# Exact scores of two heads side by side in row tiles, PSUM's banks regrouped, and TensorE's order found by a search

### What is the reference?

```python
# x: (4, 2048, 256), 16 heads of 16 columns
xn = layernorm(x)
# first half ("causal"): softmax over the lower triangle
scores = q @ k.T * hd ** -0.5
att = softmax(where(tril, scores, -inf))
shaped = beta * att + alpha * Id - gamma * MC
y1 = shaped @ xn_heads
# second half ("class"): tokens are split in two classes by a similarity,
# and a token attends to the tokens of its own class and to 5 register tokens
l = where(key_mask, (q * scale) @ k.T, -inf)
y2 = softmax(l) @ v           # both masks for the register tokens
out = x + y1 + (y2 @ W_proj + b_proj)
```

### Which lines change?

The six products of a head now lie in the 64 rows of its own half: three of them with the masks and the maximum in a first part (`MAIN_ROWS`), three in a second part (`REST_ROWS`). The scores of two heads are four matmuls in two row tiles, two for each head, accumulated; one exponential reads both heads (two banks). The masks on the diagonal are added in row tiles as well. PSUM is now two pairs of score banks, three single slots and the output bank; an item takes two slots, and each is reduced by an instruction of its own. The register items take two accumulated matmuls for each head. The order is no longer made by rules of thumb but by a beam search over a model of the engines.

```diff
+SRING = 4
+SLOTS = 3
...
-ROWS = HALF + MAX_ROW + 2
+MAIN_ROWS = MAX_ROW + 2
+REST_ROWS = MASK_ROW
...
-    at = HALF * (par if first < 3 else 1 - par) + D * (first % 3)
+    at = HALF * par + D * (first % 3)
...
-def by_parity(ap, par):
-
-    return ap.rearrange("p (a two) t -> p two a t", two=2)[:, par, :, :]
+def of_part(ap, part):
+
+    return ap.rearrange("p (a two) t -> p two a t", two=2)[:, part, :, :]
+
+
+def part_of_run(run):
+
+    return run[0] // 3
...
-                sp.dma_start(by_parity(dst[run_rows(par, run), :, :], par),
+                sp.dma_start(of_part(dst[run_rows(par, run), :, :], part_of_run(run)),
...
-JOB_BANKS = [x % 2 if x < JOBS.index(("mean",)) else x % 3 for x in range(len(JOBS))]
+JOB_BANKS = [x % (SRING - 1 if x < JOBS.index(("mean",)) else SRING) for x in range(len(JOBS))]
...
+FULL, ROWS_TILED, COLS_TILED = 0, 1, 2
+SWITCH, DRAIN, RELEASE = 0.105, 0.17, 0.05
+LOADING, TURNING, STORING = 12.0, 7.5, 2.3
+WIDTH_OF_SEARCH = 24
...
+    def matmuls(self, tiling, us, *ready):
+        self.tensor = max((self.tensor + (SWITCH if tiling != self.tiling else 0.0),) + ready) + us
+        self.tiling = tiling
+        return self.tensor + DRAIN
+    def on_vector(self, ready, us):
+        self.vector = max(self.vector, ready + 0.04) + us
+        return self.vector + 0.08
+    def on_scalar(self, ready, us):
+        self.scalar = max(self.scalar, ready + 0.06) + us
+        return self.scalar + 0.11
...
+    def take_slots(self, kind, rest, tiling, tensor_us, vector_us, *ready, count=1):
+        self.emit(kind, self.k, *rest)
+        places = [(self.k + x) % SLOTS for x in range(count)]
+        made = self.matmuls(tiling, tensor_us, *ready, *(self.slots[x] + RELEASE for x in places))
+        for x in places:
+            read = self.on_vector(made, vector_us)
+            self.slots = self.slots[:x] + (read,) + self.slots[x + 1:]
+        self.k += count
+        return read
...
+            read = pace.take_slots("item", rest, ROWS_TILED, w / 2400 + (0.12 if diag else 0.005), w / 960 + 0.075,
+                                   pace.loaded[units[u][0]], count=2)
+            if last:
+                pace.packed = pace.on_vector(read, 0.8)
...
+            pair = 2 * (pace.e % 2)
+            ready = [pace.banks[pair], pace.banks[pair + 1]]
...
+    def outlook(pace):
+
+        by_tensor = pace.tensor + main_left[pace.main] + tensor_left[pace.items]
+        by_vector = max(pace.vector, pace.tensor) + vector_left[pace.items]
+        return by_tensor + VECTOR_SHARE * by_vector
+
+    paces = [Pace()]
+    for _ in range(len(main) + len(stream)):
+        grown = []
+        for pace in paces:
+            if pace.main < len(main):
+                new = replace(pace)
+                if put_main(new):
+                    grown.append(new)
+            if pace.items < len(stream) and pace.main >= ITEMS_FROM:
+                new = replace(pace)
+                if put_item(new):
+                    grown.append(new)
+        best = {}
+        for pace in sorted(grown, key=outlook):
+            place = pace.main
+            if best.setdefault(place, 0) < 3:
+                best[place] += 1
+                best.setdefault("kept", []).append(pace)
+            if len(best.get("kept", ())) == WIDTH_OF_SEARCH:
+                break
+        paces = best["kept"]
+    pace = min(paces, key=lambda one: one.tensor)
...
-        slots = [ps(f"slot{s}", [P, 2, QB], F32) for s in range(2)]
+        slots = ps("slot", [P, SLOTS, QB], F32)
...
-                if kind in kind_slots and event[1] >= 2:
-                    pe.wait_ge(slot_used, event[1] - 1)
+                if kind in kind_slots and event[1] + (kind == "item") >= SLOTS:
+
+                    pe.wait_ge(slot_used, event[1] + (kind == "item") - SLOTS + 1)
...
-                        h = 2 * a + par
                         rows = slice(HALF * par, HALF * par + MAX_ROW)
-                        mm = nc.tensor.matmul(slots[k % 2][:, par, 0:w], qt[n % BUFS][rows, h, q0:q0 + P],
-                                              kt[n % BUFS][rows, h, kb * QB:kb * QB + w], start=True, stop=not diag)
+                        mm = nc.tensor.matmul(slots[:, (k + par) % SLOTS, 0:w], qt[n % BUFS][rows, 2 * a, q0:q0 + P],
+                                              kt[n % BUFS][rows, 2 * a, kb * QB:kb * QB + w],
+                                              start=True, stop=not diag)
+                        if not diag:
+                            mm.then_inc(slot_made, 1)
                     if diag:
-                        for par in range(2):
-                            mm = nc.tensor.matmul(slots[k % 2][:, par, w - 2 * P:w - P], const["ident_bf"][:, :],
-                                                  const["mask_max"][:, :], start=False, stop=True)
-                    mm.then_inc(slot_made, 1)
+                        for x in range(2):
+                            for par in range(2):
+                                rows = slice(HALF * par, HALF * (par + 1))
+                                mm = nc.tensor.matmul(slots[:, (k + par) % SLOTS, w - 2 * P:w - P],
+                                                      const["ident_halves"][rows, x, :], const["mask_max"][rows, x, :],
+                                                      start=False, stop=(x == 1))
+                                if x == 1:
+                                    mm.then_inc(slot_made, 1)
...
+                    for part in range(2):
+                        for h in range(HG):
+                            mm = nc.tensor.matmul(slots[32 * h:32 * h + 32, k % SLOTS, :],
+                                                  qr[:, (n % GPB) * HG // 2 + h // 2, part, h % 2, :],
+                                                  kt[n % BUFS][:, h // 2 * 2 + part, kb * QB:(kb + 1) * QB],
+                                                  start=(part == 0), stop=(part == 1))
...
-                    s, h = event[1:]
+                    s, a = event[1:]
                     u, j = steps[s]
                     n, i = units[u]
-                    e = exps_before[s] + h
-                    if e >= SRING:
-                        pe.wait_ge(exp_done, e - SRING + 1)
+                    e = exps_before[s] + a
+                    if e >= 2:
+                        pe.wait_ge(exp_done, e - 1)
                     else:
-                        pe.wait_ge(job_free[e], JOB_BANKS.count(e))
+                        for bank in (2 * e, 2 * e + 1):
+                            pe.wait_ge(job_free[bank], JOB_BANKS.count(bank))
+                    pair = score[:, 2 * (e % 2):2 * (e % 2) + 2, :]
                     if i == REG_UNIT:
                         pe.wait_ge(reg_rows_in, 32 * (n % GPB + 1))
                         for jj in range(TILES):
-                            for hh in range(HG):
-                                c = (jj * HG + hh) * 8
-                                mm = nc.tensor.matmul(score[:, e % SRING, c:c + 8],
-                                                      kt[n % BUFS][0:ROWS, hh, jj * P:(jj + 1) * P],
-                                                      qr_exp[0:ROWS, (n % GPB) * HG + hh, 0:8], start=True, stop=True)
+                            for aa in range(HG // 2):
+                                c = (jj * HG + 2 * aa) * 8
+                                for part in range(2):
+                                    rows = slice(0, HALF + (MAIN_ROWS, REST_ROWS)[part])
+                                    mm = nc.tensor.matmul(pair[:, 0, c:c + 16],
+                                                          kt[n % BUFS][rows, 2 * aa + part, jj * P:(jj + 1) * P],
+                                                          qr_exp[rows, (n % GPB) * HG // 2 + aa, part, :, 0:8],
+                                                          start=(part == 0), stop=(part == 1))
...
-                        mm = nc.tensor.matmul(score[:, e % SRING, lo:QB], kt[n % BUFS][0:ROWS, h, j * P:(j + 1) * P],
-                                              qt[n % BUFS][0:ROWS, h, i * QB + lo:(i + 1) * QB],
-                                              start=True, stop=not diag)
+                        for part in range(2):
+                            for par in range(2):
+                                rows = slice(HALF * par, HALF * par + (MAIN_ROWS, REST_ROWS)[part])
+                                mm = nc.tensor.matmul(pair[:, par, lo:QB],
+                                                      kt[n % BUFS][rows, 2 * a + part, j * P:(j + 1) * P],
+                                                      qt[n % BUFS][rows, 2 * a + part, i * QB + lo:(i + 1) * QB],
+                                                      start=(part == 0), stop=(part == 1 and not diag))
                         if diag:
-                            mm = nc.tensor.matmul(score[:, e % SRING, lo:lo + P], const["ident_bf"][:, :],
```

(141 more changed lines are left out.)

198 lines of the change are left out of this document (138 added, 60 removed).

### What does the profiler show before the change?

The page is one execution under the profiler, slowest core; times in us unless marked ns, Lnnn a source line. Parts: engine busy times, 40 slices in busy tenths (PEclk is TensorE's granted clock), DMA queues, the critical chain, the costliest instruction groups (busy, mean ns, idle before and its releaser), DMA issues.

```text
span 852.8 us, 13261 instructions; the slowest of 8 cores (848.2 to 852.8 us)
## 1 busy us (share of the span) xinstructions
PE 792.7 (93%) x5246; PEld 254.3 (30%) x5246; DVE 597.2 (70%) x751; ACT 518.6 (61%) x1023; POOL 61.3 (7%) x60
## 2 busy tenths in 40 slices
PE   5998789958799999999999999999999999999997
PEld 2363233522232332332322223222322223222333
DVE  3973066836668688788787987899788987897012
ACT  1243211313377777677787776777677776777883
POOL 0642000014300000000000000000000000000000
PEclk9999989987889999999999999999999999999999
DMA  7825800837570240510601500070000000000001
GB/s 203 286 100 112 148 1 1 135 81 168 130 134 1 48 66 1 87 32 1 118 1 23 96 1 2 2 116 2 2 1 2 1 2 2 1 1 1 3 16 35
DMA packets 26774, 46.09 MB, mean 54 GB/s; under 512 B 6392, under 2 KB 17152, under 8 KB 26392
## 3 DMA queue, kind: packets, MB, share of 16 engines
q1 hardware_dynamic: 26712, 45.25, 25.3%
HBM read 32.23 MB, written 10.51 MB: 50 GB/s over the span
## 4 chain that ended last, share of the span: by engine, by line
PE 69%; DVE 9%; ACT 6%; issue 3%; DMA 3%; SPq 1%; POOL 1%; ACTq 0%; DVEq 0%; POOLq 0%
PE att_score L1095 22%; PE att_o_ps L1123 21%; PE att_slot L1048 13%; DVE att_part_max L1277 6%; ACT prob L1207 4%; PE att_score L598 3%; PE att_score L581 2%; DMA ops_qt<-q_parts 1%; PE att_slot L1052 1%; PE att_slot L1170 1%; PE att_score L575 1%; PE att_slot L1160 1%; PE att_score L1099 1%; PE att_score L1086 1%; DMA q_parts<-prob 1%
## 5 line engine op out<-in xcount | busy, mean ns | idle before, releaser
L1277 DVE TENSOR_REDUCE att_part_max<-att_slot 128x2 f32<-128x1024 f32 (+1 forms) x416 | 474.8, 1180 | 122.0 <-PE att_slot L1048 76.5
L1207 ACT ACTIVATE prob<-att_score 128x512 f32<-128x512 f32 (+3 forms) x900 | 448.3, 554 | 150.2 <-PE att_score L1095 114.0
L1095 PE MATMUL att_score<-ops_qt,ops_kt 124*128 124x512 bf16 (+3 forms) x896 | 285.4, 365 | 4.8 <-ACT prob L1207 4.0
L1048 PE MATMUL att_slot<-ops_kt,ops_qt 58*128 58x512 bf16 (+1 forms) x832 | 159.5, 381 | 15.5 <-DVE att_part_max L1277 8.4
L1095 PEld LDWEIGHTS att_score<-ops_qt,ops_kt 124*128 124x128 bf16 x896 | 73.4, 97 | 238.1 <-ACT prob L1207 170.6
L1123 PE MATMUL att_o_ps<-prob,v_f 128*17 128x512 f32 x1024 | 134.5, 598 | 0.0
L1048 PEld LDWEIGHTS att_slot<-ops_kt,ops_qt 58*128 58x128 bf16 x832 | 39.7, 93 | 144.8 <-issue 76.5
L1123 PE MATMUL att_o_ps<-prob,v_a 128*17 128x512 f32 (+3 forms) x768 | 80.6, 491 | 0.0
L598 PE MATMUL att_score<-prob,w_f 128*128 128x512 f32 x48 | 30.6, 772 | 10.0 <-ACTq L625 10.0
L323 PE MATMUL cls_bank<-ops_kt,w_p 128*128 128x512 f32 x64 | 32.3, 660 | 7.9 <-DMA ops_kt<-in_x_t 6.9
L619 DVE TENSOR_TENSOR prob<-att_score,prob 128x512 f32<-128x512 f32 x24 | 16.6, 691 | 29.2 <-ACT prob L611 23.9
(11 more groups left out here) (153 smaller groups left out, 419.9 us busy)
## 6 DMA issues: line engine op xcount, KB each, us to landing
ops_kt<-in_x_t SPq DMA_DIRECT2D x16, 512.0 KB, 7.9
k_parts<-prob SPq DMA_DIRECT2D x32, 192.0 KB, 3.3
ops_kt<-k_parts SPq DMA_DIRECT2D x16, 384.0 KB
ops_kt<-k_parts SPq DMA_DIRECT2D x16, 256.0 KB
q_parts<-prob SPq DMA_DIRECT2D x16, 192.0 KB, 3.1
ops_qt<-q_parts SPq DMA_DIRECT2D x16, 192.0 KB
prob<-in_x_own SPq DMA_DIRECT2D x1, 2048.0 KB, 16.5
ops_kt<-k_parts SPq DMA_DIRECT2D x16, 128.0 KB
```

The lines of the kernel that those rows point to most:

```text
L1048: mm = nc.tensor.matmul(slots[k % 2][:, par, 0:w], qt[n % BUFS][rows, h, q0:q0 + P], kt[n % BUFS][rows, h, kb * QB:kb * QB + w], start=Tru ...
L1095: mm = nc.tensor.matmul(score[:, e % SRING, lo:QB], kt[n % BUFS][0:ROWS, h, j * P:(j + 1) * P], qt[n % BUFS][0:ROWS, h, i * QB + lo:(i + 1 ...
L1207: nc.scalar.activation(prob[:, s % PRING, h, lo:QB], score[:, e % SRING, lo:QB], ACT.Exp, scale=SCALE).then_inc(exp_done, 1)
L1277: nc.vector.tensor_reduce(maxima[:, :, a, t, kb:kb + 1], slots[k % 2][:, :, 0:w], AX.X, ALU.max)\
```

### How long did it take before?

| | before |
|---|---|
| median time | 855.61 us |
| span of the profiled execution (slowest core) | 852.8 us |
| TensorE (PE) busy | 792.7 us (93%) |
| VectorE (DVE) busy | 597.2 us (70%) |
| ScalarE (ACT) busy | 518.6 us (61%) |
| GpSimd (POOL) busy | 61.3 us (7%) |
| chain of work that ended last, by engine | PE 69%, DVE 9%, ACT 6% |
| item reductions, 128x1024, VectorE | x416, 474.8 us |
| exponentials, ScalarE | x900, 448.3 us |
| score matmuls, 124 rows | x896, 285.4 us |
| item matmuls, 58 rows | x832, 159.5 us |
| value matmuls, class (two instructions for each fp32 product) | x1024, 134.5 us |
| value matmuls, causal | x768, 80.6 us |
| 550 to 600 us: PE, DVE, ACT busy of 50 us | 49.86, 44.73, 37.68 |
| 700 to 750 us: PE, DVE, ACT busy of 50 us | 49.46, 40.07, 36.57 |
| 750 to 800 us: PE, DVE, ACT busy of 50 us | 48.75, 31.22, 37.74 |
| 800 to 853 us: PE, DVE, ACT busy of 53 us | 45.64, 9.06, 34.63 |

### What was predicted before the run?

TensorE's tiling changes bound the kernel before, VectorE becomes the nearer class-step limit after: 47 us class plus 24 us causal make 71, less some 5 for waits; 855.6 - 66 gives about 790 us, 8 times in 10 between 766 and 826.

### Faster or slower?

New time over old: 0.957, so faster.

The kernel takes 818.77 us (median of 4 runs, 817.65 to 820.12) against 855.61 us before: a ratio of 0.957, 95% interval 0.955 to 0.959. In the experiments further down some cores ran at a lower mean granted clock in many executions (0.81 to 0.95 against 0.96 to 0.98), so those kernels are told by their fastest execution and by rows of stretches with a granted clock of 1.00; the kernel before has 854 to 855 us there at best.

The account below looks back on a forecast made before the run.

Parts of the forecast that it names:

- the 5 us set aside for waits: Whole kernel: some 5 us taken off the gain for waits between TensorE and VectorE, as three single slots leave little in store.
- The price of about 0.11 us for a change: TensorE, class steps: each change of tiling costs about 0.11 us, and a step before the change has six.
- six changes less four had given 2.37: TensorE, class step: two changes left around the product with values, 2.81 - 4 x 0.11 = 2.37 us.
- VectorE becomes the nearer limit: Class steps: four reductions of 512 columns take 2.44 us, so 0.37 us saved for 128 steps, 47 us.
- the columns stay the same: TensorE: scores and items share row tiles, while the columns it streams do not change; no time booked.
- The last unit of 16 steps: Kernel's last unit, in which TensorE has no items: said to stay as it is.
- The causal half: 96 causal steps, narrower and with fewer items: an estimated gain of 24 us.
- The head, said to stay: Head of the kernel: said to stay as it is, with no gain or loss booked.
- four changes less in every step at 56 us: TensorE, 128 class steps: from 2.81 to 2.37 us each, 56 us, before VectorE's limit cuts it.
- The rival: Row-tile pairs wait: 0.2 us more per two-head score, 448 pairs add some 90 us, near 865 us; slower by over 0.3%: 0.08.

### Why was the prediction right in its mechanism and too large in its gain?

The forecast was 790 us, 66 us less than before; 818.8 us were measured, 37 us less, inside the range of 766 to 826 us but near its upper end. The forecast had some 24 us too many for the class half and 2 for the causal half, and the head lost 8 us that it had put at nothing; the 5 us set aside for waits made up for a small part.

**The main cause of the gain.** TensorE lost time at every change between full array, row tiles and column tiles, and the change cut these from 1183 to 523 behind the head, from six to two in a class step with two items. Such a step went from 2.81 to 2.48 us. The price of about 0.11 us for a change, read as the difference between a score that follows a score (0.22 us) and one that follows an item (0.33 us), held: with half of every reduction left out the step took 2.40 us, where six changes less four had given 2.37. That TensorE, not VectorE, had set the pace before was shown by the same relief in the kernel before, whose step stayed at 2.81 us. The Trainium skill, "TensorEngine Tiling (Array Packing)", Key Properties, says that a change of the tiling mode drains TensorE; the trace agrees, with 0.11 us for each.

**What the forecast put down to the tiles belongs in good part to the order.** It took the row tiles as the thing that removes the changes. With the scores put back on the whole array under the new order the kernel took 831.5 us, so under this order the tiles are worth some 13 us of the 37: four scores in one block had already cut the changes to 865. And with the tiles kept but the list made by the old rules the kernel took 899.4 us, slower than before, with only 495 changes. The forecast took off 5 us for the waits of three single slots; what they cost depends on the order. The old rules ask for the items 0.66 and 2.25 us apart, where VectorE needs 1.24 us for one, and the step took 2.91 us; moving one item ahead of the scores made it 2.47 us and the kernel 33 us faster. The new banks and the exponential for two heads were not tried alone.

**The class half: the step that failed.** The forecast said that VectorE becomes the nearer limit and took 2.81 - 2.44 = 0.37 us for all 128 class steps, 47 us. The class half gained 23.0 us.

- The reduction of 512 columns takes 0.62 us, not 0.61, so the step is 2.48 us: 1.3 us less gain in 32 steps.
- Work outside the plain steps was left out. A group of 32 steps takes 88.7 us, of which 32 steps of 2.48 are 79.4, so 9.3 us lie outside, where the group before had 96.15 - 32 x 2.81 = 6.2. Of that growth of 3.1 us, 2.3 are not VectorE's limit: with half of every reduction left out a group of 85.3 us still has 85.3 - 32 x 2.40 = 8.5 us outside. A transpose on the whole array now stands between row tiles and lengthens a step by 0.30 us in that kernel, by 0.10 us in the kernel before; and the register items take 128 matmuls in place of 64, though the forecast said that the columns stay the same. Together 11.8 - 1.3 - 3.1 = 7.4 us for a group, and 7.5 was measured in the second.
- The gain is not to be had 128 times. The last unit of 16 steps has no items, which the forecast itself said and counted its steps all the same; in the unit ahead of it only 8 steps still had two items before the change. The fourth group, of these two units, gained 0.8 us where 11.8 were booked.

**The causal half** was put at 24 us without a working and gave 21.7 us.

**The head, said to stay, became 7.8 us longer.** With half of every reduction left out and the order unchanged it is as short as before (232.4 us), so the reductions of the items placed in the head cost it most of that time; the same relief took 2.5 us off the head of the kernel before (medians of the eight cores, 229.9 and 227.4 us). Which wait in it carries the cost was not isolated; in the trace the reduction that finds the ends of the similarity starts at 188.7 us, 15 us later than before, behind a block of item reductions.

**VectorE's work cuts the gain, but not alone.** With half of every reduction left out the new kernel took 793.8 us: some 25 us go to VectorE, which in a class group is busy 84.9 of 88.7 us. Even then the class half took 337.1 us, 34 us less than before, where the forecast had put four changes less in every step at 56 us. That VectorE's way of release matters too was shown by joining two reductions into one where possible: a little less work, and 942.3 us, since a slot then comes free too late. **The rival** in which row tiles wait for their weights or stop at each accumulation did not happen: the eight matmuls of four heads in row tiles take 0.88 us with VectorE relieved, the four on the whole array 0.97 us, of which 0.11 is the change of tiling behind them.

### What carries over to other kernels?

Where matmuls of different tilings alternate, count the changes in a step and price one from the timeline (the start-to-start distance across a change less that within a tiling): putting like beside like may be worth as much as a new tiling. Then count the steps that really have the pattern, and add up everything in the whole group, the odd steps and the next engine's work too, before the gain is booked. With a ring of few slots (three here) the consumer's time for one piece is the distance at which the producer has to offer the pieces, and each piece should be released as soon as it is read.

### What was not expected of the hardware?

A step with four more changes of tiling can be shorter than one without them: before the change 2.81 us with six changes and two double slots, in the new layout under the old rules 2.91 us with two changes and three single slots, for which TensorE has to wait. And 555 reads of PSUM, the wide ones among them over two banks, made the kernel 124 us slower than 832 narrow ones, though VectorE's summed time fell by 5 us, because a busy sum says nothing of when a bank comes free.
